# Attention: row maxima turned and sent in two halves, two early units among the first group's maxima

## The diff under test

The maxima of a group are turned and sent in two halves, query tiles 0 to 3 and 4 to 7, and the query tile is laid out with the half ahead of the head, so that each query load becomes two DMAs. The low half is turned after slot 10 of the 22. In the first group, units 0 and 1, which need the low half alone, are placed from slot 13 on among the maxima. The maxima of later groups are placed up to two units later, a lag that shrinks to nothing by the fourth group. The second group's queries and keys are loaded behind the first half's transfer, and the third group's and the prefetched weights behind the second. The splitting of the prefetched weights (ScalarE, GpSimd) moves from ahead of the first exponential to units 4 to 11. Blank lines are left out of the diff.

```diff
...
         key = K_dram[g, HEAD_DIM * part:HEAD_DIM * (part + 1), cols]
         sp.dma_start(KT[rows, slot, cols], key.unsqueeze(0).broadcast_to([count, HEAD_DIM, cols.stop - cols.start])
                      ).then_inc(k_in, 16)
-        query = Q_dram[REP * g:REP * (g + 1), 0:HEAD_DIM * count, cols]
-        sp.dma_start(QT[rows, slot, :, cols], query.rearrange("h r n -> r h n")).then_inc(q_in, 16)
+        for half in range(cols.start // BLOCK, cols.stop // BLOCK):
+            query = Q_dram[REP * g:REP * (g + 1), 0:HEAD_DIM * count, BLOCK * half:BLOCK * (half + 1)]
+            sp.dma_start(QT[rows, slot, half, :, :], query.rearrange("h r n -> r h n")).then_inc(q_in, 16)
         at += count
...
                  (3, (0, 1), 512), (3, (2, 3), 512)] + [(q, (j,), 1024) for q in range(4, 8) for j in range(REP)]
         NS = len(SLOTS)
         LATE_SLOT = next(k for k, (q, _, _) in enumerate(SLOTS) if q * P >= SEQ - BLOCK)
-        TURN_AFTER = 4
+        LOW = next(k for k, (q, _, _) in enumerate(SLOTS) if q == HALF)
+        LOW_UNITS = next(u for u, unit in enumerate(UNITS) if any(q + count > HALF for _, q, count in unit))
         RING = E.shape[1]
         SCALE = HEAD_DIM ** -0.5
-        MT = MAX_PARTS * REP * TILES
+        MT = MAX_PARTS * REP * HALF
         STEPS = 4
-
+        SPLIT_FROM = 4
+
+        LOW_TURNED = LOW + STEPS
         stream = []
         for n in range(GROUPS + 1):
-            for i in range(NS if n < GROUPS else 0):
-                if n and i == TURN_AFTER:
-                    stream.append(("turn_max", n - 1))
-                stream.append(("max", n, i))
-        stream.append(("turn_max", GROUPS - 1))
-
-
+            for k in range(NS if n < GROUPS else 0):
+                if n and k == (1 if n == 1 else STEPS):
+                    stream.append(("turn_max", n - 1, 1))
+                stream.append(("max", n, k))
+                if k == LOW_TURNED:
+                    stream.append(("turn_max", n, 0))
+        stream.append(("turn_max", GROUPS - 1, 1))
         MAX_AT = (-11.5, -11.47, -10.96, -10.58, -9.9, -9.73, -8.92, -8.69, -8.57, -8.25, -7.99, -7.62, -7.28, -6.96,
                   -6.54, -6.14, -5.58, -5.16, -5.04, -4.23, -3.97, -3.12)
...
         TURN_AT, AHEAD = -0.99, {(4, 0): -0.19}
         VALUES_AT = (2.62, 2.62, 2.62, 2.44, 3.02, 2.66, 2.81, 2.42, 2.41)
         KEEP_AT, BACK_AT = (7.21, 11.58), 12.22
-        placed = [(NU * e[1] + (MAX_AT[e[2]] if e[0] == "max" else TURN_AT), 0, e) for e in stream]
-        placed += [(U + AHEAD.get((U % NU, j), j / REP), 1, ("score", U, j)) for U in range(ALL) for j in range(REP)]
-        placed += [(U + VALUES_AT[U % NU], 2, ("values", U)) for U in range(ALL)]
+        FIRST_SCORES, FIRST_VALUES = 13, (20, 21)
+
+        def late(g, k):
+
+            return max(0, 2 - 0.8 * (g - 1 + max(k, 1) / NS)) if g else 0
+
+        def at(event):
+
+            if event[0] == "max":
+                _, g, k = event
+                return NU * g + MAX_AT[k] + late(g, k)
+            if event[0] == "turn_max":
+                _, g, half = event
+                if (g, half) == (0, 1):
+                    return at(("max", 1, 0)) + 0.01
+                return NU * g + TURN_AT + late(g + 1, STEPS) if half else at(("max", g, LOW_TURNED)) + 0.01
+            U = event[1]
+            if event[0] == "score":
+                if U < LOW_UNITS:
+                    return MAX_AT[FIRST_SCORES + REP * U + event[2]]
+                return U + AHEAD.get((U % NU, event[2]), event[2] / REP) - max(0, 6 - U) / 8
+            return MAX_AT[FIRST_VALUES[U]] if U < LOW_UNITS else U + VALUES_AT[U % NU]
+
+        placed = [(at(e), 0, e) for e in stream]
+        placed += [(at(e), 1, e) for e in (("score", U, j) for U in range(ALL) for j in range(REP))]
+        placed += [(at(e), 2, e) for e in (("values", U) for U in range(ALL))]
         for G in range(GROUPS):
             placed += [(NU * G + KEEP_AT[half], 3, ("keep", G, half)) for half in range(2)]
             placed.append((NU * G + BACK_AT, 4, ("back", G)))
...
         mx = core.sb("att_max", [P, 2, REP, TILES])
         mx_rest = core.sb("att_max_rest", [P, 2, REP, TILES])
-        mx_part = core.sb("att_max_part", [P, 2, MAX_PARTS, REP, TILES], BF16)
-        mx_T = core.sb("att_max_T", [MT, 2, P], BF16)
+        mx_part = core.sb("att_max_part", [P, 2, 2, MAX_PARTS, REP, HALF], BF16)
+        mx_T = core.sb("att_max_T", [MT, 2, 2, P], BF16)
         oT = core.sb("att_oT", [P, 2, 2, HALF * P])
         o_den = core.sb("att_o_den", [P, TILES, REP])
         ps_s = pairs[0:2]
...
             return sum(key == q for U in range(units) for key, q, _ in UNITS[U % NU])
+        def queries_in(g):
+
+            return 96 * (g // KEPT + 1) - (0 if g % KEPT else 48)
+
         def max_rows(slot):
             return slot[0:MT, 0, 0:P // 2].bitcast(BF16)
...
         with nc.Block() as block:
             @block.sync
             def _(sp):
+                def load_maxima(g, half):
+
+                    sp.wait_ge(s_read, IN_S[("turn_max", g, half)] + 1)
+                    to = QT[STACK:ROWS, g % KEPT, half, :, :].rearrange("m h (q n) -> m (h q) n", n=P)
+                    sp.dma_start(to, mx_T[:, g % 2, half, :]).then_inc(max_in[g % KEPT], 16)
+
                 finish_parts(sp)
-                for g in range(1, KEPT):
-                    load_group(sp, g)
-                for n, (weight, _, _) in enumerate(prefetch):
-                    sp.dma_start(w_raw[n][:, :, :], weight.rearrange("(c p) n -> p c n", p=P)
-                                 ).then_inc(w_in[n], 16)
                 for g in range(GROUPS):
-                    sp.wait_ge(s_read, IN_S[("turn_max", g)] + 1)
-                    sp.dma_start(QT[STACK:ROWS, g % KEPT, :, :].rearrange("m h (q n) -> m h q n", n=P),
-                                 mx_T[:, g % 2, :]).then_inc(max_in[g % KEPT], 16)
+                    load_maxima(g, 0)
+                    if g == 0:
+                        load_group(sp, 1)
+                    sp.wait_ge(max_in[g % KEPT], 32 * (g // KEPT) + 16)
+                    load_maxima(g, 1)
+                    if g == 0:
+                        for n, (weight, _, _) in enumerate(prefetch):
+                            if n:
+                                load_group(sp, 2)
+                            sp.dma_start(w_raw[n][:, :, :], weight.rearrange("(c p) n -> p c n", p=P)
+                                         ).then_inc(w_in[n], 16)
                     if g >= 1 and g + KEPT - 1 < GROUPS:
                         sp.wait_ge(t_ready, REP * NU * g)
                         if REP * (g + KEPT) > EARLY_HEADS:
...
                         load_first_turn(sp, g - 2)
                 for slot in range(KEPT):
                     uses = len(range(slot, GROUPS, KEPT))
-                    for one, each in ((q_in[slot], 48), (k_in[slot], 48), (max_in[slot], 16)):
+                    for one, each in ((k_in[slot], 48), (max_in[slot], 32)):
                         sp.wait_ge(one, each * uses)
+                    sp.wait_ge(q_in[slot], queries_in(slot + KEPT * (uses - 1)))
             @block.gpsimd
             def _(pool):
-                for n, (_, w_hi, w_lo) in enumerate(prefetch):
-                    for c in range(KC):
-                        pool.wait_ge(w_split, KC * n + c + 1)
-                        nc.gpsimd.tensor_tensor(w_lo[:, c, :], w_raw[n][:, c, :], w_hi[:, c, :], ALU.subtract
-                                                ).then_inc(w_rest, 1)
                 zero = pool.to_reg(0.0)
                 for U in range(ALL):
                     pool.wait_ge(e_ready, REP * U + REP)
...
                             nc.gpsimd.affine_select(e, e, [[0, REP], [1, P]], ALU.is_ge, zero, base=0,
                                                     channel_multiplier=-1).then_inc(causal, 1)
                         a += count * P
+                    if 0 <= U - SPLIT_FROM < KC * len(prefetch):
+                        n, c = divmod(U - SPLIT_FROM, KC)
+                        _, w_hi, w_lo = prefetch[n]
+                        pool.wait_ge(w_split, KC * n + c + 1)
+                        nc.gpsimd.tensor_tensor(w_lo[:, c, :], w_raw[n][:, c, :], w_hi[:, c, :], ALU.subtract
+                                                ).then_inc(w_rest, 1)
                     if U == ALL - 2 * NU:
                         sum_weights(pool, nc.gpsimd, buf, 0)
                     if 0 <= U - (ALL - NU) < SPLIT_EARLY:
...
             @block.scalar
             def _(act):
-                for n, (_, w_hi, _) in enumerate(prefetch):
-                    act.wait_ge(w_in[n], 16)
-                    for c in range(KC):
-                        nc.scalar.copy(w_hi[:, c, :], w_raw[n][:, c, :]).then_inc(w_split, 1)
                 act.wait_ge(late_stored, 16 * LATE_STORES)
                 for event in ORDER:
                     if event[0] == "score":
...
```

(62 more changed lines are left out.)

## The computation

```python
def _L0_attn_ref(x, Wq, Wk, Wv, Wo):          # x: (2, 1024, 512); 32 query heads, 8 key/value heads of 16
    ...
    xq = apply_rotary_emb((x @ Wq).reshape(b, s, N_HEADS, HEAD_DIM))
    xk = apply_rotary_emb((x @ Wk).reshape(b, s, N_KV_HEADS, HEAD_DIM))
    xv = (x @ Wv).reshape(b, s, N_KV_HEADS, HEAD_DIM)
    xk = jnp.repeat(xk, N_REP, axis=2)        # N_REP = 4
    xv = jnp.repeat(xv, N_REP, axis=2)
    scores = jnp.einsum('bqhd,bkhd->bhqk', xq, xk) / math.sqrt(HEAD_DIM)
    causal = jnp.tril(jnp.ones((s, s), dtype=bool))
    scores = jnp.where(causal[None, None], scores, -jnp.inf)
    probs = jax.nn.softmax(scores.astype(jnp.float32), axis=-1)
    out = jnp.einsum('bhqk,bkhd->bqhd', probs, xv).reshape(b, s, N_HEADS * HEAD_DIM)
    return out @ Wo
...
x = x + _L0_attn_ref(_layernorm(x), ...)       # the change acts here
x = x + _L0_ffn_ref(_layernorm(x), ...)        # one 512x512 product
x = x + _L1_attn_ref(_layernorm(x), ...)       # linear attention with decays, 32 heads of 128
x = x + _L1_ffn_ref(_layernorm(x), ...)        # a product with a routed low-rank part
```

## The kernel as it stood

| | us |
|---|---|
| time, median of 3 runs | 1011.78 (1011.09 to 1012.34) |
| the profiled execution's own time | 1009.8 |
| its span, slowest core | 1008.3 |
| spans of the 8 cores | 1006.0 to 1008.3 |
| PE (TensorE matmul) busy | 953.6 (95%) |
| DVE (VectorE) busy | 566.6 (56%) |
| ACT (ScalarE) busy | 533.8 (53%) |
| POOL (GpSimd) busy | 481.7 (48%) |
| mean granted TensorE clock, by core | 0.971 to 0.976 of full speed |

### Its profile

The page is one execution under the profiler, slowest core; times in us unless marked ns, Lnnn a source line. Parts: engine busy times, 40 slices in busy tenths (PEclk is TensorE's granted clock), DMA queues, the critical chain, the costliest instruction groups (busy, mean ns, idle before and its releaser), DMA issues.

```text
span 1008.3 us, 17755 instructions; the slowest of 8 cores (1006.0 to 1008.3 us)
## 1 busy us (share of the span) xinstructions
PE 953.6 (95%) x6954; PEld 765.1 (76%) x6954; DVE 566.6 (56%) x954; ACT 533.8 (53%) x930; POOL 481.7 (48%) x435
## 2 busy tenths in 40 slices
PE   3969899999999899889999999999999999999998
PEld 2853344444443477889999999999999999999996
DVE  4569677777773167754445445544544544544524
ACT  4430777676678544835554554554455455455432
POOL 5430511111134442747657665765766666576440
PEclk9985799999999999999999999999999999999999
DMA  6138023113300000231342232133133213403200
GB/s 203 48 108 194 10 42 59 30 37 82 83 27 2 11 1 1 84 93 34 105 125 55 93 106 94 54 106 125 36 112 106 84 64 105 118 30 105 70 27 21
DMA packets 41385, 72.91 MB, mean 72 GB/s; under 512 B 5686, under 2 KB 10998, under 8 KB 41303
## 3 DMA queue, kind: packets, MB, share of 16 engines
q1 hardware_dynamic: 41303, 71.78, 24.9%
HBM read 67.11 MB, written 4.46 MB: 71 GB/s over the span
## 4 chain that ended last, share of the span: by engine, by line
PE 54%; DVE 5%; POOL 3%; ACT 2%; issue 1%; DVEq 0%; ACTq 0%
PE bank L1830 21%; PE bank L1807 13%; PE bank L1820 4%; PE bank L1918 4%; PE bank L1879 3%; POOL l_qg_lo L1026 2%; PE bank L1279 2%; PE bank L1908 1%; PE bank L1894 1%; PE bank L1905 1%; POOL l_prior_keys_values L1458 1%; PE bank L2122 1%; PE bank L1895 1%; PE bank L1906 1%; DVE l_partial_sums L1664 1%
## 5 line engine op out<-in xcount | busy, mean ns | idle before, releaser
L763 DVE TENSOR_REDUCE att_max<-bank 128x1 f32<-128x640 f32 (+7 forms) x176 | 176.2, 1027 | 48.2 <-PE bank L806 45.5
L726 ACT ACTIVATE att_exp<-bank 128x512 f32<-128x512 f32 x288 | 161.4, 598 | 60.8 <-PE bank L827 56.7
L704 POOL TENSOR_SCALAR_AFFINE_SELECT att_exp<-att_exp 128x512 f32<-128x512 f32 x64 | 41.0, 659 | 171.9 <-ACT att_exp L726 171.7
L1683 DVE TENSOR_TENSOR l_prior_keys_values<-l_prior_keys_values,l_k_scales 128x256 f32<-128x256 f32 x96 | 100.7, 1087 | 38.2 <-ACT l_prior_keys_values L1547 38.1
L803 PE MATMUL bank<-att_KT,att_QT 96*128 96x512 bf16 (+3 forms) x384 | 108.5, 364 | 11.0 <-PEq L232 7.5
L1026 POOL TENSOR_TENSOR l_qg_lo<-l_qg_raw,l_qg_hi 128x512 fp32r<-128x512 f32 x64 | 84.8, 1336 | 54.6 <-ACT l_qg_hi L1016 54.6
L827 PE MATMUL bank<-att_QT,att_KT 99*128 99x512 bf16 (+3 forms) x384 | 102.4, 334 | 8.7 <-DMA att_QT<-att_max_T 4.4
L1830 PE MATMUL bank<-l_kv_first_hi,l_rows 128*128 128x256 f32 x672 | 108.8, 284 | 0.0
L1830 PE MATMUL bank<-l_kv_second_hi,l_rows 128*128 128x256 f32 x672 | 108.0, 282 | 0.0
L1830 PEld LDWEIGHTS bank<-l_kv_first_hi,l_rows 128*128 128x128 f32 x672 | 92.0, 188 | 1.6
L1830 PEld LDWEIGHTS bank<-l_kv_second_hi,l_rows 128*128 128x128 f32 x672 | 91.4, 188 | 1.7 <-ACT l_kept_products L1531 1.1
(11 more groups left out here) (281 smaller groups left out, 2079.8 us busy)
## 6 DMA issues: line engine op xcount, KB each, us to landing
l_qg_raw<-in_L_weights SPq DMA_DIRECT2D x64, 256.0 KB, 3.7
l_kv_first_raw<-in_L_weights SPq DMA_DIRECT2D x32, 256.0 KB, 4.3
l_decays<-in_decays SPq DMA_DIRECT2D x16, 512.0 KB, 5.7
l_out_raw<-in_L_weights SPq DMA_DIRECT2D x32, 256.0 KB, 2.9
l_kv_second_raw<-in_L_weights SPq DMA_DIRECT2D x32, 256.0 KB, 4.4
query_parts<-att_exp SPq DMA_DIRECT2D x24, 128.0 KB, 2.4
att_QT<-query_parts SPq DMA_DIRECT2D x7, 384.0 KB, 6.0
att_exp<-in_L_attn_qkv SPq DMA_DIRECT2D x7, 256.0 KB, 8.7
```

Source lines behind the costliest of these rows:

```text
L704: nc.gpsimd.affine_select(e, e, [[0, REP], [1, P]], ALU.is_ge, zero, base=0, channel_multiplier=-1).then_inc(causal, 1)
L726: nc.scalar.activation(E[:, U % RING, j, :], score_bank(i), ACT.Exp, scale=SCALE).then_inc(e_ready, 1)
L763: dve.tensor_reduce(mx[:, g % 2, heads[0]:heads[-1] + 1, q], columns(slot, q, len(heads), step), AX_X, ALU.max).then_inc(s_read, 1)
L1683: ins = dve.tensor_tensor(keys, keys, buf.k_scales[:, HP * g:HP * g + HP, t:t + 1].broadcast_to([P, HP, P]), ALU.mult)
```

## A guess before measuring

The prediction took the attention stage as bound by TensorE, busy 222.48 of 233 us from 112 us. Terms -3.5 - 4 - 2 + 3.5 + 1 gave about -5, taken as 6 us gained: 1006 us, range 1000.5 to 1011.5.

## On the chip

The kernel now needs 1.0% more time.

| | before | changed |
|---|---|---|
| time, median | 1011.09 us (1009.9 to 1012.34, 5 runs) | 1027.91 us (1017.85 to 1119.33, 5 runs) |
| profiled execution, slowest core's span | 1008.3 us | 1016.9 us |
| spans of the cores | 1006.0 to 1008.3 us | 1010.7 to 1016.9 us |
| last reciprocal of the attention, mean of 8 cores | 340.9 us | 348.0 us |
| mean granted clock by core | 0.971 to 0.976 | 0.979 to 0.985 |

The change makes the kernel slower: the ratio is 1.0101, 95% interval [1.0075, 1.0127]. The median on the changed side is raised by executions in which some cores had a lower granted clock, so the ratio leaves out the two slowest, and of the three that it keeps (1017.85, 1018.57 and 1027.91 us) the last still had two cores at 0.954 and 0.958.

What follows compares the result with a forecast made beforehand.

Steps and rivals of the forecast that it cites:

- The cost of the extra turn: In each group, the extra turn takes one of two maxima slots: about 0.1 to 0.2 us a time, 1 us in all.
- The early units' 3.5 to 5 us: Units 0 and 1, moved among the first maxima, leave the TensorE-bound stretch: about 5 us, perhaps 3.5 as neighbouring matmuls overlap.
- The first group's maxima: Early units need about 7 us at low clock where TensorE has 2 to 3 us free: first maxima end 3 to 4 us later.
- The earlier clock: Denser TensorE feeding from about 88 us raises its clock before the bound stretch, worth half of 106 to 114 us: 4 us.
- The waits for the first transfer and the first exponentials: Waits of 1.52 us for the maxima's transfer and 0.67 us for first exponentials, held up by weight casts, go: 2 us.
- The rival, late keys and queries and a low clock: Second group's queries and keys land late, low clock stays through the crowded stretch: 1014 us; slower given 0.11.

## Looking back

### Why the prediction of a gain of 6 us was wrong

The forecast was 1006 us and likely faster; the kernel became 1.0% slower. The main cause is the extra turn of the low half of the maxima in every group. With that turn taken out from the second group on, the ratio to the kernel before fell from 1.0101 [1.0075, 1.0127] to 1.0021 [0.9957, 1.0085], and the attention stage (the start of its last reciprocal, as a mean of the cores) ended at 340.0 us where the changed kernel's ended at 348.0 and the old one's at 340.9. That edit also put each turn back at its old position; without the lag, where the positions are the same on both sides, taking the low turns out was worth 8.1 us with the early units and 8.3 us without them. So seven groups pay 1.1 to 1.2 us each.

- **The cost of the extra turn, put at 0.1 to 0.2 us a time and 1 us in all.** This term was mis-sized by a factor of eight, and it decides the sign. The forecast named the slot that the turn takes, but its figure leaves no room for a wait on that slot: the turn's own transposition is 0.24 us and its copy 0.21 us. The scores for the maxima go through two slots that TensorE fills and VectorE empties in turns, and the low turn takes one of them. TensorE then can't fill the next slot while VectorE reduces the last, and it issues in order, so the scores and values behind it wait too: from slot 10's scores to the next values it was 2.09 us with the turn, 1.09 us without it and 1.08 us in the old kernel. A group took 30.9 us with it and 29.7 us without. The Trainium skill's "Perfetto Trace Analysis", section "Optimization Strategy", says that the same gap repeating on the engine that should be saturated can mean that PSUM or SBUF buffers are too few; the trace agrees: ahead of slot 11 TensorE has a gap of 0.44 or 0.45 us in each of four steady groups, in front of a ring of two slots.
- **The early units' 3.5 to 5 us, said to leave a stretch bound by TensorE.** This step failed. TensorE's share of 222.48 in 233 us was an average that began at 112 us, while the units began at 106.03 us beside the second group's first maxima, where VectorE and the two slots set the pace. With units 0 and 1 early and no lag the attention ended at 346.8 us, with them at their old place at 346.6 us; with one turn it was 338.7 and 338.3 us. These differences are within the noise of one execution, and neither is a gain. The stretch that they had left took 11.4 us without them and 11.7 us with them. They had been hidden there already; moving them ahead put them beside other maxima with the same limit.
- **The first group's maxima, put at 3 to 4 us later.** This term erred the other way. They ended at 98.3 us against 96.6 us before, as means of the cores, 1.8 us later, and most of that isn't the early units': without lag they ended at 98.2 us with the units early and at 98.0 us with the units at their old place, and with one turn at 97.9 and 97.4 us.
- **The earlier clock, put at 4 us.** The mechanism came true and the gain didn't: on core 0 the granted clock was 1.00 from 92 us on (before: 0.50 up to 114 us), but VectorE was busy 4.94 of the 5 us from 92 to 97. Then TensorE waited for VectorE and was busy 4.71 of the 7 us between 97 and 104, and the clock was 0.74 (core 0) and 0.50 (core 3) between 105 and 110; on core 4, with 4.83 of 7 us, it stayed at 1.00. The forecast's reading that TensorE had been fed densely from 106 us is off as well: before, it was busy 3.30 of the 5 us from 105 to 110 and 5.00 of 5 from 110 to 115.
- **The waits for the first transfer and the first exponentials, 2 us.** They went. Taken together with the earlier units and the clock, though, the first group's results were divided (its "back") at 146.8 us against 147.7 us before, as means of the cores, 0.9 us earlier, with the maxima of later groups still behind. With one turn, no early units and no lag it was at 147.8 us. Part of what was won came back as a wait for the weight splits, which now run beside the units: the first division waits 0.28 us for GpSimd's last split in the changed kernel, and 1.09 us in the one without early units and lag. No run put the splits back, so what else they cost is open; in that last kernel the distance from the second group's turn to the third's was still 31.2 us, against 29.9 us before, and 29.7 us from the third on.
- **The lag had no term.** It moves maxima off the positions that had been set by hand between scores and values. Taking it out ended the attention 1.2 us earlier (348.0 to 346.8 us) with two turns and 1.3 us (340.0 to 338.7 us) with one. Stretching it over all groups, which packs the maxima less, ended it at 357.9 us, with 32.2 to 34.3 us a group: the displacement costs, and tight packing doesn't explain it.
- **The rival, late keys and queries and a low clock, at 1014 us.** It named the right side for another reason. In the changed kernel's trace no wait for these loads shows between 80 and 130 us on core 0; the waits from 99.9 to 111.3 us are between TensorE and VectorE, and of ScalarE for TensorE.

What is left of the change helped. With one turn, no early units and no lag the attention ended 2.6 us before the old kernel's (338.3 against 340.9 us), and a steady group took 29.7 us instead of 29.9 to 30.2. The old kernel's matmuls wait for the maxima's transfer in each group from the second on, 0.20 to 0.58 us and 2.85 us in all on core 0, as here:

```profile
227.65 0.39 PE L827 MATMUL bank<-att_QT,att_KT 99*128 99x512 bf16 x1 [0.55 <-DMA att_QT<-att_max_T]
```

In the kernel with one turn, no early units and no lag no matmul does, which fits transfers in two halves with the low one ahead; no run tested that part alone. The whole times don't separate (ratio 0.9997 [0.9957, 1.0037]).

So on the attention end, from 340.9 us: -2.6 for the rest of the change, +0.4 for the early units, +1.3 for the lag, +8.0 for the low turns, which gives 348.0. Of these the early units' 0.4 is within noise. The ratio of 1.0101 is more than these 7.1 us, or 0.7%: the executions of 1017.85 and 1018.57 us alone give 1.007, and the one of 1027.91 us makes up the rest, for a reason that stays open.

### What to carry to other kernels

An instruction that takes a place in a two-buffer ring can cost as much as the other buffer's emptying, here 1.0 us for 0.24 us of work beside a reduction of 0.96 us, so count slots before durations and multiply by every repetition. Work that fills idle time of a non-limiting engine is free where it stands: before crediting its removal, read the windows of just that stretch and see which engine the others wait for. A hand-set interleaving holds only at its own offsets; a fractional shift of one stream against another is a new schedule, to be measured as one.

### What the runs showed of the hardware

Halving a small operation saves nothing. At the median, the copy of the turned maxima took 0.21 us for 48x128 elements where the whole had taken 0.22 us for 96x128, and the steps that split the maxima took 0.17 us for 16 columns, single ones 0.4 to 0.9 us, against 0.17 to 0.18 us for 32. VectorE was busy 24.33 us in a steady group against 23.51 us before, so two halves cost nearly two wholes.
